# Mixture-of-experts stage: first choices, then second choices, added into the output by the scatter

## The chip, the cores and the metric

The kernel runs on one core of one Trainium2 chip. The metric is the device time of one execution in microseconds (us), as the median of a few runs. The engines are called by their names in the profile: PE (TensorE, the matrix engine, with PEld for its weight loads), DVE (VectorE), ACT (ScalarE), POOL (GpSimd) and SP (SyncE, which issues DMAs).

## The reference, cut to what matters

64 sequences of 128 tokens with 128 features (`x`) go through a gated cross-attention to 77 context rows each, and then through a mixture of 8 experts of which each token uses 2:

```python
x = x + tanh(g_xattn) * attention(layernorm(x), ctx_768, Wq, Wk, Wv, Wo)   # 16 heads of 8
h = layernorm(x)
scores = softmax(h @ Wg)                          # 8 experts
top, idx = top_k(scores, 2)
top = top / (top.sum(-1) + 1e-8)
gate, value = h @ W11[e], h @ W12[e]              # 128 -> 256
expert_out[e] = (gate * sigmoid(gate) * value) @ W2[e]
x = x + tanh(g_ffn) * sum_k top[k] * expert_out[idx[k]]
```

All is float32. There are 8192 tokens, so 16384 pairs of token and expert.

## The kernel before

**Stage 1, attention.** One step per sequence. All engines run the same list of steps, skewed by lags (`s.has(-8)` is the part that works for the sequence eight steps back), through a helper `run` that writes out the first and the last steps and puts the middle ones in a hardware loop of four steps. Semaphores tie the engines together; `need(engine, step, signal, lag)` is a wait. The order of the instructions on each engine is written by hand. In a step PE computes scores, then keys, values and queries of a later sequence (L625 to L628), then transposes the probabilities (L639), multiplies them with the values (L673, L678), and ends with the output projection, the router's logits and four small products (L690 to L697) whose end is the signal `wo_done`. DVE begins a step when that signal has come: it adds the attention to `x_all` (L742), copies logits and counts out of PSUM (`lrt`, L750, 24 columns), then does the row numbers (`dest`, L760), statistics, top 8 (L766), the maximum of the scores (L820) and its subtraction (L828). ACT takes the exponential of the probabilities (L537) and most PSUM copies. POOL spreads keys and values, computes `rstd` and `shift` (L469, L472), the row of each pair in its expert's list (`row8`, `prow`, `nextrow`, L478 to L491), and issues two indirect DMAs (L495) that scatter the normalised token and its number, a row of 132 numbers, to `expert_in` in DRAM. The rows of one expert lie together there, first and second choices mixed. ACT also keeps the eight best logits of each token (`m8_all`, L572).

**Tables.** DVE then turns the eight counts into a table of 135 tiles of 128 rows, each with its expert and first row (L862 to L896), while SP writes padding rows behind each expert's list. The exponentials of the gates are computed here for all tokens at once (L579).

**Stage 2, experts.** One step per tile. SP loads a tile (`xe`, L957), five steps ahead. PE transposes it (L1003), multiplies it with the expert's first weights (L1010), and two steps later with the second (L1021). ACT and DVE do the gated activation; DVE copies the result to a ring of four buffers `ye` (L1062), once the scatter that used that buffer four tiles ago has landed:

```python
dve.wait_ge(y_out[s.slot(-2)], (s.turn(-6) + 1) * 16)
need(dve, s, y_done)
dve.tensor_copy(out=ye[:, s.slot(-2), :], in_=ps_y[:, s.par(0), 0:D])
```

POOL copies the tile's destination rows (`to`, L968), and one step later issues the indirect DMA of the tile before (L972) from `ye` to `expert_out` in DRAM, a row of 128 numbers for each pair. The steps are written out up to tile 15, loop from 16 to 127 in turns of sixteen, and are written out again from 128 on.

**Stage 3, gathering.** In 16 chunks of four sequences, SP loads the first and the second choice's results (L1086), ACT multiplies one by its gate (L1112), DVE multiplies the other and adds `x_all` (L1124), adds the two (L1129), and SP stores the sum to `out` (L1089). Each stage is a block of its own, with all engines joined between blocks.

Of the kernel before, what the change touches and what calls it, by code (L numbers as in the profile page):

```python
# [5 lines left out]
P = 128  # L6
ALU = mybir.AluOpType
# [22 lines left out]
def flamingo_block(nc, x, ctx_in, mask, g_xattn, g_ffn, wq, wk, wv, wo, wg, w11, w12, w2, out):  # L30
# [16 lines left out]
    TILES = TOPK * NTOK // P + TILES_PAD  # L47
# [3 lines left out]
    with ExitStack() as es:  # L51
# [8 lines left out]
        m8_all = sb("m8_all", [P, NB, E])  # L60
# [12 lines left out]
        expert_in = nc.dram_tensor("expert_in", [E * SLOTS + TILES_PAD * P, ROW], F32, kind="Internal")  # L73
        expert_out = nc.dram_tensor("expert_out", [TOPK * NTOK, D], F32, kind="Internal")
# [5 lines left out]
        eoff = sb("eoff", [P, E])  # L80
        etab = sb("etab", [P, 4, E])
        eint = sb("eint", [P, 3, E], I32)
        lower = sb("lower", [P, E, E])
        iota_t = sb("iota_t", [P, TILES])
        past = sb("past", [P, TILES, E])
        pastr = sb("pastr", [P, TILES, E])
# [11 lines left out]
        gate_d = sb("gate_d", [P, NB, E])  # L98
        gate_s = sb("gate_s", [P, 3, NB])
        gate_w = sb("gate_w", [P, TOPK, NB])  # L100
# [8 lines left out]
        YR = 8  # L109
        CB = 4  # L110
        yk = sb("yk", [P, YR, TOPK, CB, D])

# [30 lines left out]
        lrt = sb("lrt", [P, 2, 3, E])  # L143
# [4 lines left out]
        nextrow = sb("nextrow", [P, E])  # L148
        row8 = sb("row8", [P, 2, E])
        prow = sb("prow", [P, 2, TOPK, E])  # L150
        dest = sb("dest", [P, 2, TOPK], U32)
# [36 lines left out]
        m8_kept = sem("m8_kept")  # L188
# [13 lines left out]
        s_gate = sem("s_gate")  # L202
        s_gate_d = sem("s_gate_d")
        s_gate_exp = sem("s_gate_exp")
# [11 lines left out]
        s_y = [sem(f"s_y{i}") for i in range(YR)]  # L216
        s_sum = sem("s_sum")
        s_out = sem("s_out")
        s_half_sum = sem("s_half_sum")
        s_scaled = sem("s_scaled")  # L220
# [16 lines left out]
        class Plan:  # L237

            def __init__(self, total, unroll, first, loop0, loop1, last):
                assert first % unroll == 0 and loop0 % unroll == 0 and loop1 % unroll == 0  # L240
                self.total, self.unroll, self.first, self.loop0, self.loop1, self.last = total, unroll, first, loop0, loop1, last
# [27 lines left out]
        def run(eng, plan, step, before_loop=lambda: None, turn=lambda j, looped: None):  # L269

            u = plan.unroll
            for s in range(plan.first, plan.loop0):
                if s % u == 0:
                    turn(s // u, False)
                step(Step(plan, s // u, s % u, False))
            before_loop()
            with eng.Fori(plan.loop0 // u, plan.loop1 // u) as j:
                turn(j, True)
                for off in range(u):
                    step(Step(plan, j, off, True))  # L280
            for s in range(plan.loop1, plan.last + 1):
                if s % u == 0:
                    turn(s // u, False)
                step(Step(plan, s // u, s % u, False))

        FIRST, LOOP0 = -UNROLL, 3 * UNROLL
        attend = Plan(NB, UNROLL, FIRST, LOOP0, NB - 2 * UNROLL, NB + 7)
        experts = Plan(TILES, 16, -16, 16, (TILES - 4) // 16 * 16, TILES + 2)
# [8 lines left out]
            m8_kept: (-6,), pick_done: (-6,), row8_done: (-7,), prow_done: (-7,), next_done: (-7,), dest_done: (-8,),  # L297
# [34 lines left out]
        with ExitStack() as ps_es:  # L332
# [9 lines left out]

            @block.sync
            def _(sp):
# [18 lines left out]
                for k in range(TILES_PAD):  # L363
                    sp.dma_start(expert_in[E * SLOTS + k * P:E * SLOTS + (k + 1) * P, :], padrow[:, :]).then_inc(s_tail, 16)

                sp.wait_ge(s_tab, TAB_TAIL)
                _, ends = nc.values_load_multi_w_load_instructions(
                    eint[0:1, 0, :], engines=[mybir.EngineType.SP], min_val=0, max_val=E * SLOTS - P,
                    skip_runtime_bounds_check_because="an expert has at most NTOK rows of its NTOK + P")
                for row in ends:  # L370
                    sp.dma_start(expert_in[bass.ds(row, P), :], padrow[:, :]).then_inc(s_tail, 16)
                sp.wait_ge(s_tail, (TILES_PAD + E) * 16)

            @block.gpsimd
            def _(pool):
# [39 lines left out]
                def constants_of_routing():  # L415
# [5 lines left out]
                    pool.memset(turn_add[:, :], UNROLL)  # L421
# [4 lines left out]
                    for rows_of in (nextrow, eoff):  # L426
                        pool.iota(rows_of[:, :], pattern=[[SLOTS, E]], base=0, channel_multiplier=0,
                                  allow_small_or_imprecise_dtypes=True)
                    pool.iota(iota_e[:, :, :], pattern=[[0, TOPK], [1, E]], base=0, channel_multiplier=0,
                              allow_small_or_imprecise_dtypes=True)  # L430
                    pool.iota(iota_t[:, :], pattern=[[1, TILES]], base=0, channel_multiplier=0,
                              allow_small_or_imprecise_dtypes=True)
                    pool.wait_ge(const_pool, VALUES + 3)
# [6 lines left out]
                    for r in range(UNROLL):  # L440
                        last = pool.iota(pay[:, r, :, D:D + 1].bitcast(I32), pattern=[[NTOK, TOPK]], base=r - UNROLL,
                                         channel_multiplier=NB, allow_small_or_imprecise_dtypes=True)
# [634 lines left out]
        with nc.Block() as block:  # L1077
            def chunk(t, j):
                return t[:, bass.ds(j * CB, CB), :]
# [80 lines left out]
```

## Time and profile before

| | us |
|---|---|
| median of 3 runs | 733.69 (731.85 to 734.36) |
| the profiled execution | 739.4 |
| its span, first to last instruction | 737.6 |
| attention stage, till its last indirect DMA is issued | 0 to 474 |
| tables, block change, first tiles' load | 474 to 481 |
| expert stage, first transpose to last scatter's issue | 481 to 696 |
| gathering stage, first load to the end | 700 to 738 |

The profile was taken of one execution, whose own time is above the median. "Busy" is time in which an engine executes; DMA issues, waits and branches don't count. In the timelines each row begins with the start in us from the span's start, then the duration in us, the engine and the line of the kernel; the bracket at its end says how long the engine had been idle and what ended that.

### The profile page before, as it was taken

To read this page: it belongs to the slowest core of one execution; us is meant where nothing else is said; L and a number is where in the kernel's file an instruction comes from. 1 tells how busy PE (TensorE), PEld (TensorE's weight loads), DVE (VectorE), ACT (ScalarE), POOL (GpSimd) and SP (SyncE) were. 2 spreads that over 40 slices of the span, in tenths; PEclk is the share of its full clock that TensorE was granted. 3 is DMA by queue.
4 is the path that set the end of the run, shared out by engine and by line. 5 is a ranking of instruction groups with operands and counts; after the bars stand their busy time and mean duration, and the time that the engine had idled before them with its cause. 6 is when DMAs were issued, how large, how long until landed. Compare 5 with 4: busy or idle time off the path is not lost. (4 is left out here: it accounts for less than half of the span.)

```text
span 737.6 us, 21569 instructions
## 1 busy us (share of the span) xinstructions
PE 632.2 (86%) x5915; PEld 587.1 (80%) x5916; DVE 584.3 (79%) x1890; ACT 424.2 (58%) x1051; POOL 508.8 (69%) x973
## 2 busy tenths in 40 slices
PE   3999999999999999999999972089999999999300
PEld 2788999999999999999999972089999999998300
DVE  4777999999999999999999962556787788775277
ACT  3455777777777777777777752134444444444164
POOL 5442677777777777777777767537888888878600
PEclk9987999999999999999999995589999999999755
DMA  8900011111111111111111000123333333332099
GB/s 223 292 18 12 29 40 37 37 34 38 38 38 38 34 34 38 33 38 38 38 38 32 24 23 31 55 66 86 89 84 88 91 88 89 86 83 81 29 338 345
DMA packets 60552, 54.76 MB, mean 74 GB/s; under 512 B 9262, under 2 KB 51059, under 8 KB 60513
## 3 DMA queue, kind: packets, MB, share of 16 engines
q1 hardware_dynamic: 44496, 30.31, 14.7%
q0 software_dynamic: 8416, 17.06, 6.9%
q10 hardware_dynamic: 7600, 6.93, 3.4%
q8 instruction: 18, 0.29, 0.2%
q14 instruction: 22, 0.17, 0.1%
HBM read 32.01 MB, written 22.71 MB: 74 GB/s over the span
## 5 line engine op out<-in xcount | busy, mean ns | idle before, releaser
L495 POOL DMA_INDIRECT expert_in<-pay,dest x128 | 130.2, 1018 | 53.2 <-issue 52.5
L972 POOL DMA_INDIRECT expert_out<-ye,to x135 | 136.2, 1009 | 31.5 <-POOL to L968 18.9
L1010 PE MATMUL ps_h<-xeT,w1e 128*128 128x128 f32 x1080 | 145.8, 278 | 0.4 <-issue 0.4
L1010 PEld LDWEIGHTS ps_h<-xeT,w1e 128*128 128x128 f32 x1080 | 132.9, 194 | 2.7 <-issue 2.0
L673 PE MATMUL ps_ao<-vbd,probT 128*128 128x54 f32 x1024 | 124.6, 276 | 0.0
L673 PEld LDWEIGHTS ps_ao<-vbd,probT 128*128 128x128 f32 x1024 | 121.5, 195 | 1.4 <-ACT probT L546 0.2
L989 ACT ACTIVATE sg<-ps_h 128x256 f32<-128x256 f32 x135 | 51.9, 384 | 89.2 <-PE ps_h L1010 89.2
L828 DVE TENSOR_TENSOR prob<-ps_s,smax 128x1024 f32<-128x1024 f32 (+1 forms) x128 | 96.4, 794 | 2.2
L543 ACT ACTIVATE vkq<-ps_t 128x461 f32<-128x461 f32 x64 | 35.7, 557 | 107.7 <-PE ps_t L628 97.6
L1055 DVE TENSOR_TENSOR ff<-sg,ps_h 128x256 f32<-128x256 f32 x135 | 56.9, 421 | 48.5 <-ACT sg L989 36.2
L820 DVE TENSOR_REDUCE smax<-ps_s 128x16 f32<-128x1232 f32 x64 | 91.5, 1430 | 2.6 <-PE ps_s L616 2.6
L1021 PE MATMUL ps_y<-w_s,ff 128*128 x540 | 83.1, 277 | 1.6 <-DVE ff L1055 1.6
L1069 DVE TENSOR_SCALAR w1e<-w_s 128x512 f32 x135 | 77.1, 572 | 5.0 <-PE ps_h L1010 3.1
L537 ACT ACTIVATE prob<-prob 128x1232 f32<-128x1232 f32 x64 | 77.9, 1217 | 0.1
L469 POOL TENSOR_TENSOR rstd<-vare,neg_half 128x2 f32<-128x2 f32 x71 | 50.8, 715 | 34.0 <-DVE vare L806 33.9
L1021 PEld LDWEIGHTS ps_y<-w_s,ff 128*128 128x128 f32 x540 | 71.1, 192 | 3.0 <-issue 2.8
L984 ACT ACTIVATE xeT<-ps_x 128x128 f32<-128x128 f32 x135 | 37.5, 278 | 43.6 <-PE ps_x L1003 43.2
L329 POOL TENSOR_TENSOR kbd<-kq_low,khead 128x308 fp32r<-128x308 f32 x64 | 46.6, 728 | 22.7 <-DVE kq_low L843 21.5
L1003 PE MATMUL ps_x<-ident,xe 128*128 128x128 f32 x135 | 37.9, 281 | 23.9 <-DMA xe<-expert_in 23.7
L968 POOL TENSOR_TENSOR to<-xe,no_row 128x1 uint32<-128x1 uint32 x135 | 34.4, 255 | 20.2 <-DVE ye L1062 17.4
L611 PE MATMUL ps_s<-mask_b,first_b 128*128 (+1 forms) x256 | 46.3, 303 | 1.6 <-DVE kbd L329 0.9
L1062 DVE COPY ye<-ps_y 128x128 f32<-128x128 f32 x135 | 38.4, 285 | 7.1 <-DMA expert_out<-ye,to 6.3
(145 smaller groups left out, 1521.7 us busy)
## 6 DMA issues: line engine op xcount, KB each, us to landing
xe<-expert_in SPq DMA_DIRECT2D x135, 66.0 KB
yk<-expert_out SPq DMA_DIRECT2D x32, 256.0 KB, 6.0
ctxT<-in_ctx ACTq DMA_DIRECT2D x64, 96.0 KB, 1.9
out<-x_all SPq DMA_DIRECT2D x16, 256.0 KB, 6.3
expert_out<-ye,to POOLq DMA_INDIRECT x135
w_s<-in_L_ffn_W SPq DMA_DIRECT2D x2, 1024.0 KB, 10.6
expert_in<-pay,dest POOLq DMA_INDIRECT x128, 2.4
w_s<-in_L_ffn_W SPq DMA_DIRECT2D x8, 128.0 KB, 5.8
```

Of the source, the lines that this page charges most:

```text
L469: pool.tensor_tensor(out=rstd[:, k, :], in0=vare[:, k, :], in1=neg_half[:, :], op=ALU.pow).then_inc(rstd_done, 1)
L495: pool.indirect_dma_start(out=expert_in[:, :], out_offset=bass.IndirectOffsetOnAxis(ap=dest[:, s.par(-8), c:c + 1], axis=0), in_=pay[:, s. ...
L537: act.activation(prob[:, s.par(-1), :], prob[:, s.par(-1), :], ACT.Exp).then_inc(exp_done, 1)
L673: pe.matmul(ps_o[:, :, 2 * c * VW:2 * (c + 1) * VW], probT[:, c * P:(c + 1) * P], vb[:, 0, 2 * c:2 * c + 2, :].rearrange("p h d -> p (h d) ...
L820: dve.tensor_reduce(out=smax[:, s.par(0), :].rearrange("p (g h) -> p g h", g=GROUPS), in_=sc, axis=AX_X, op=ALU.max).then_inc(max_done, 1)
L828: last = dve.tensor_tensor(out=part, in0=sc[:, :, :, lo:hi], in1=top.to_broadcast([P, GROUPS, HPG, hi - lo]), op=ALU.subtract)
L972: pool.indirect_dma_start(out=expert_out[:, :], out_offset=bass.IndirectOffsetOnAxis(ap=to[:, s.slot(-3), :], axis=0), in_=ye[:, s.slot(-3 ...
L989: act.activation(sg[:, s.par(0), :], ps_h[:, s.slot(0), 0:I], ACT.Silu).then_inc(silu_done, 1)
L1010: last = pe.matmul(ps_h[:, s.slot(0), c * P:(c + 1) * P], w1e[:, s.slot(0), c * P:(c + 1) * P], xeT[:, s.slot(0), :], start=True, stop=True)
L1021: last = pe.matmul(ps_y[:, s.par(0), 0:D], ff[:, s.slot(-2), c * P:(c + 1) * P], w2_s[:, bass.ds(e, 1), c, :].rearrange("p a n -> p (a n)" ...
L1055: dve.tensor_tensor(out=ff[:, s.slot(0), :], in0=sg[:, s.par(0), :], in1=ps_h[:, s.slot(0), I:2 * I], op=ALU.mult).then_inc(f_done, 1)
L1069: dve.tensor_scalar(out=w1e[:, s.slot(2), :], in0=w1_s[:, bass.ds(e, 1), :].rearrange("p a n -> p (a n)"), scalar1=1.0, scalar2=None, op0= ...
```

## The change

- The two choices get lists of their own: `expert_in` has two halves, and the counts, row numbers and tables have a second index for the choice. In the small products that count (L697) one matmul with 16 columns takes the place of two with 8 that were summed, so four become two, and the copy `lrt` has 40 columns for 24.
- Each half has 64 + 7 tiles, so there are 142 tiles for 135. All tiles of first choices come ahead of all tiles of second ones.
- The gates are computed per sequence in stage 1 and travel as one more number in the scattered row: POOL subtracts the maximum (`gate_sub`), ACT takes the exponential with its sum and adds two numbers up in two small operations (`gate_exp`, `gate_sum`, `gate_den`), DVE takes the reciprocal at the start of the next step, behind `lrt` (`gate_inv`), and ACT writes the two gates into the row, ahead of its exponential of the probabilities (`gate_done`). ACT's copy to `m8_all` goes. `dest` has four buffers for two.
- SP stores `x_all` of each sequence to `out` in stage 1. In stage 2 the copy `ye` multiplies by the gate, and the indirect DMA adds its rows to `out`. Ahead of the first scatter of second choices POOL waits for all scatters of first choices. The steps 64 to 79 are written out, between two loops.
- Stage 3 is gone, and so is the gates' computation at the start of stage 2. SP and ACT share the padding rows.

```diff
-    TILES = TOPK * NTOK // P + TILES_PAD
+    TP = NTOK // P + TILES_PAD
+    TILES = TOPK * TP
...
+        experts = Plan(TILES, 16, -16, ((16, middle), (middle + 16, (TILES - 4) // 16 * 16)), TILES + 2)
...  SP, stage 1
+                    if s.has(-4):
+                        need(sp, s, x1_done, -1)
+                        sp.dma_start(to_out.rearrange("a t d -> (a t) d"), rows(x_all, s, -4)).then_inc(s_out, 16)
...  POOL, stage 1, between shift and row8
+                        need(pool, s, max8_done, -1)
+                        need(pool, s, gate_exp, -2)
+                        pool.tensor_tensor(out=gate_d[:, k, :], in0=m8[:, k, :], in1=m8[:, k, 0:1].to_broadcast([P, E]),
+                                           op=ALU.subtract).then_inc(gate_sub, 1)
...
                         need(pool, s, dest_done)
+                        need(pool, s, gate_done)
...  ACT, stage 1, behind xn1 and ahead of the exponential of prob
+                    if s.has(-8):
+                        need(act, s, gate_inv)
+                        act.activation(pay[:, s.slot(-8), :, D + 1], gate_e[:, s.par(-8), 0:TOPK], ACT.Copy,
+                                       scale=gate_r[:, s.par(-8):s.par(-8) + 1]).then_inc(gate_done, 1)
...  ACT, stage 1, behind pay
-                        act.activation(rows(m8_all, s, -6), m8[:, s.par(-6), :], ACT.Copy).then_inc(m8_kept, 1)
+                        act.activation(gate_e[:, k, :], gate_d[:, k, :], ACT.Exp, accum_out=gate_s[:, k, 0:1]).then_inc(gate_exp, 1)
+                        act.activation(gate_s[:, k, 1:2], gate_s[:, k, 0:1], ACT.Identity, bias=gate_e[:, k, 0:1],
+                                       scale=GATE_EPS).then_inc(gate_sum, 1)
+                        act.activation(gate_s[:, k, 2:3], gate_s[:, k, 1:2], ACT.Identity, bias=gate_e[:, k, 1:2],
+                                       scale=1.0).then_inc(gate_den, 1)
...  DVE, stage 1, between lrt and dest
+                        need(dve, s, gate_den, -1)
+                        need(dve, s, gate_done, -2)
+                        dve.reciprocal(out=gate_r[:, k:k + 1], in_=gate_s[:, k, 2:3]).then_inc(gate_inv, 1)
...
-                        if s.looped or s.has(-10):
-                            dve.wait_ge(scat[s.slot(-10)], (s.turn(-10) + 1) * (TOPK * 16))
+                        if s.looped or s.has(-12):
+                            dve.wait_ge(scat[s.slot(-12)], (s.turn(-12) + 1) * (TOPK * 16))
...  POOL, stage 2
-                        pool.indirect_dma_start(out=expert_out[:, :], ..., bounds_check=TOPK * NTOK - 1, ...)
+                        if s.at(TP + 3):
+                            for r in range(4):
+                                pool.wait_ge(y_out[r], (TP - r + 3) // 4 * 16)
+                        pool.indirect_dma_start(out=out.rearrange("b t d -> (b t) d"), ..., bounds_check=NTOK - 1,
+                                                oob_is_err=False, compute_op=ALU.add).then_inc(y_out[s.slot(-3)], 16)
...  DVE, stage 2
-                        dve.tensor_copy(out=ye[:, s.slot(-2), :], in_=ps_y[:, s.par(0), 0:D]).then_inc(y_copied, 1)
+                        dve.tensor_scalar(out=ye[:, s.slot(-2), :], in0=ps_y[:, s.par(0), 0:D], scalar1=xe[:, s.slot(-2, 8), D + 1:D + 2],
+                                          scalar2=gains[:, 1:2], op0=ALU.mult, op1=ALU.mult).then_inc(y_copied, 1)
...  stage 3 (L1079 to L1129) removed
```

## Rows read from the trace of the kernel before

**Rows 1.** The page: span, and each engine's busy time.

```profile
span 737.6 us, 21569 instructions
PE 632.2 (86%) x5915; PEld 587.1 (80%) x5916; DVE 584.3 (79%) x1890; ACT 424.2 (58%) x1051; POOL 508.8 (69%) x973
```

**Rows 2.** Timeline of POOL, its last scatter in stage 2.

```profile
695.29 0.98 POOL L972 DMA_INDIRECT expert_out<-ye,to  x1 [0.30 <-issue]
```

**Rows 3.** Timeline of one tile of the expert loop, all engines.

```profile
585.28 0.27 PE L1003 MATMUL ps_x<-ident,xe 128*128 128x128 f32 x1
...
585.79 0.28 DVE L1062 COPY ye<-ps_y 128x128 f32<-128x128 f32 x1
...
586.33 0.27 POOL L968 TENSOR_TENSOR to<-xe,no_row 128x1 uint32<-128x1 uint32 x1
...
586.73 0.27 PE L1003 MATMUL ps_x<-ident,xe 128*128 128x128 f32 x1
...
586.86 1.00 POOL L972 DMA_INDIRECT expert_out<-ye,to  x1 [0.26 <-POOL to L968]
```

**Rows 4.** Scattered rows of stage 1, from issue to landing.

```profile
DMA to landing us min/median/max: 2.3/2.4/3.4
```

**Rows 5.** The page's DMA issues: count, KB each, us to landing.

```profile
ctxT<-in_ctx ACTq DMA_DIRECT2D x64, 96.0 KB, 1.9
```

**Rows 6.** DMA queues from 580 to 640 us: packets, MB, share of 16 engines.

```profile
q1 hardware_dynamic: 5781, 2.72, 20.1%
q0 software_dynamic: 1280, 2.54, 12.2%
```

**Rows 7.** Timeline of PE where the expert loop is left.

```profile
667.32 0.33 PE L1003 MATMUL ps_x<-ident,xe 128*128 128x128 f32 x1 [1.70 <-DMA xe<-expert_in]
```

**Rows 8.** Timeline of PE in one step of the attention loop.

```profile
250.52 0.19 PE L697 MATMUL ps_bw<-pick,ustri 128*128 128x8 bf16 x2
250.57 0.19 PE L697 MATMUL ps_bw<-pick,ones_b 128*128 128x8 bf16 x2
...
252.88 0.60 PE L639 MATMUL ps_ao<-ident,prob 128*128 128x128 f32 x4
```

**Rows 9.** Timeline of DVE in the same step.

```profile
250.91 0.35 DVE L742 SCALAR_TENSOR_TENSOR x_all<-ps_bw,gains,x_all 128x128 f32 x1 [0.17 <-PE ps_bw L697]
251.18 0.17 DVE L750 COPY lrt<-ps_bw 128x24 f32<-128x24 f32 x1
251.38 0.17 DVE L760 TENSOR_REDUCE dest<-prow 128x2 uint32<-128x16 f32 x1
```

**Rows 10.** Timeline of ACT in the same step.

```profile
250.39 1.22 ACT L537 ACTIVATE prob<-prob 128x1232 f32<-128x1232 f32 x1
253.09 0.56 ACT L543 ACTIVATE vkq<-ps_t 128x461 f32<-128x461 f32 x1 [1.48 <-PE ps_t L628]
```

**Rows 11.** Timeline of POOL in the step before.

```profile
246.87 0.72 POOL L469 TENSOR_TENSOR rstd<-vare,neg_half 128x2 f32<-128x2 f32 x1 [0.19 <-DVE vare L806]
247.67 0.19 POOL L472 TENSOR_TENSOR shift<-neg_mean,rstd 128x2 f32<-128x2 f32 x1
247.82 0.20 POOL L478 TENSOR_TENSOR row<-lrt,nextrow 128x8 f32<-128x8 f32 x1
```

**Rows 12.** Groups by line: count, busy us, mean ns, idle before.

```profile
L776 DVE RECIPROCAL rden<-ps_ao 128x16 f32<-128x16 f32 x64 | 15.4, 241 | 0.0
L572 ACT ACTIVATE m_all<-m 128x8 f32 (+1 forms) x64 | 14.7, 232 | 0.0
...
L877 DVE TENSOR_TENSOR pastr<-past,etab 128x1080 f32<-128x1080 f32 x1 | 1.3, 1285 | 0.0
...
L1043 DVE RECIPROCAL gate_s<-gate_s 128x64 f32<-128x64 f32 x1 | 0.6, 553 | 0.0
```

**Rows 13.** Timeline of POOL behind the last tiles of stage 2.

```profile
690.85 0.21 POOL L968 TENSOR_TENSOR to<-xe,no_row 128x1 uint32<-128x1 uint32 x1
...
692.23 0.22 POOL L968 TENSOR_TENSOR to<-xe,no_row 128x1 uint32<-128x1 uint32 x1
```

More of the change, by code:

```diff
@@ L59, in flamingo_block @@
         x_all = sb("x_all", [P, NB, D])
-        m8_all = sb("m8_all", [P, NB, E])
         wq_s = sb("wq_s", [P, D])
@@ L237, in flamingo_block, with __init__ @@
         class Plan:
-            def __init__(self, total, unroll, first, loop0, loop1, last):
-                assert first % unroll == 0 and loop0 % unroll == 0 and loop1 % unroll == 0
-                self.total, self.unroll, self.first, self.loop0, self.loop1, self.last = total, unroll, first, loop0, loop1, last
+            def __init__(self, total, unroll, first, loops, last):
+                assert first % unroll == 0 and all(n % unroll == 0 for loop in loops for n in loop)
+                self.total, self.unroll, self.first, self.loops, self.last = total, unroll, first, loops, last
         class Step:
@@ L271, in run, with straight @@
             u = plan.unroll
[L272 to L284, printed above, removed]
+            def straight(lo, hi):
+                for s in range(lo, hi):
+                    if s % u == 0:
+                        turn(s // u, False)
+                    step(Step(plan, s // u, s % u, False))
+            done = plan.first
+            for loop0, loop1 in plan.loops:
+                straight(done, loop0)
+                if done == plan.first:
+                    before_loop()
+                with eng.Fori(loop0 // u, loop1 // u) as j:
+                    turn(j, True)
+                    for off in range(u):
+                        step(Step(plan, j, off, True))
+                done = loop1
+            straight(done, plan.last + 1)
         FIRST, LOOP0 = -UNROLL, 3 * UNROLL
-        attend = Plan(NB, UNROLL, FIRST, LOOP0, NB - 2 * UNROLL, NB + 7)
-        experts = Plan(TILES, 16, -16, 16, (TILES - 4) // 16 * 16, TILES + 2)
+        attend = Plan(NB, UNROLL, FIRST, ((LOOP0, NB - 2 * UNROLL),), NB + 7)
+        middle = TP // 16 * 16
+        experts = Plan(TILES, 16, -16, ((16, middle), (middle + 16, (TILES - 4) // 16 * 16)), TILES + 2)
         LAGS = {
@@ L341, in flamingo_block, with pad_tails @@
             block = ps_es.enter_context(nc.Block())
+            def pad_tails(eng, h):
+                eng.wait_ge(s_tab, TAB_TAIL)
+                _, ends = nc.values_load_multi_w_load_instructions(
+                    eint[0:1, 0, h, :], engines=[(mybir.EngineType.SP, mybir.EngineType.Activation)[h]],
+                    min_val=0, max_val=TOPK * HALF - P,
+                    skip_runtime_bounds_check_because="an expert has at most NTOK rows of its NTOK + P")
+                for row in ends:
+                    eng.dma_start(expert_in[bass.ds(row, P), :], padrow[:, :]).then_inc(s_tail, 16)
             @block.sync
@@ L362, in _, with step @@
                 sp.wait_ge(s_pad, 1)
[L363 to L372, printed above, removed]
+                for h in range(TOPK):
+                    for k in range(TILES_PAD):
+                        at = h * HALF + E * SLOTS + k * P
+                        sp.dma_start(expert_in[at:at + P, :], padrow[:, :]).then_inc(s_tail, 16)
+                def step(s):
+                    if s.has(-4):
+                        need(sp, s, x1_done, -1)
+                        to_out = out[bass.ds(s.n(-4), 1), :, :] if s.looped else out[s.n(-4):s.n(-3), :, :]
+                        sp.dma_start(to_out.rearrange("a t d -> (a t) d"), rows(x_all, s, -4)).then_inc(s_out, 16)
+                run(sp, attend, step)
+                pad_tails(sp, 0)
+                sp.wait_ge(s_tail, TOPK * (TILES_PAD + E) * 16)
             @block.gpsimd
@@ new lines, in _ @@
+                link(dve.tensor_scalar(out=eint[:, 2, :, :], in0=eint[:, 1, :, :], scalar1=7, scalar2=None, op0=ALU.arith_shift_right))
+                link(dve.tensor_copy(out=etab[:, 1, :, :], in_=eint[:, 2, :, :]))
+                for h in range(TOPK):
+                    n_j = etab[:, 1, h, :].unsqueeze(1).to_broadcast([P, E, E])
+                    last = dve.tensor_tensor(out=past[:, h, 0:E, :], in0=n_j, in1=lower[:, :, :], op=ALU.mult)
+                link(last)
+                for h in range(TOPK):
+                    dve.tensor_reduce(out=etab[:, 2, h, :], in_=past[:, h, 0:E, :], axis=AX_X, op=ALU.add)
```

212 lines of the change are left out of this document (75 added, 137 removed).

## The prediction

> **What bounds the kernel now.** I read the page first, then the slices, then the timelines of each engine in the middle of each stage, and last the waits. The page shows PE as the busiest engine, with DVE close behind and POOL at 69% [rows 1]. That average hides three stages. In stage 1 PE has no gap, and a step takes 6.38 us (PE's L639 of two steps in a row starts at 246.50 and 252.88 us, [rows 8] has the second). But the others are near: DVE idles 0.17 us per step before L742 [rows 9], POOL 0.19 us before L469 [rows 11], and only ACT has real room, 1.48 us before L543 [rows 10]. In stage 2 PE again has no gap: a tile takes 586.73 - 585.28 = 1.45 us [rows 3]. POOL's own pace, seen where PE no longer holds it back, is 692.23 - 690.85 = 1.38 us per tile [rows 13], so it has 0.07 us of room. In stage 3 PE is idle; the stage is loads, small multiplications and stores.
>
> **What goes.** After the last scatter is issued at 695.29 us the kernel runs until 737.6 us [rows 1, 2]. With the change the last scatter's landing is the end. If it lands 3.4 us after its issue (below), the end comes at 698.7 us, and 38.9 us are gone. The gates' computation at the head of stage 2 goes too, but it lies beside the load of the first tile, so I give it nothing.
>
> **Seven tiles more.** 7 x 1.45 = 10.2 us [rows 3], all on PE's path.
>
> **The adding scatter.** This is the dear unknown. It can cost in two places.
>
> First the landing. DVE may write a `ye` buffer again when the scatter of four tiles earlier has landed. The scatter of tile n is issued when POOL has seen tile n+1's copy: copy at 585.79 us, the `to` at 586.33, the next scatter at 586.86 us, of the tile before it [rows 3]. With no other wait between them the issue could come 0.28 (copy) + 0.05 (signal) + 0.27 (`to`) + 0.16 (gap) = 0.76 us after the copy of tile n+1 starts. So if L is the time from issue to landing, copy(n+4) = copy(n+1) + 0.76 + L, and the period cannot be below (0.76 + L)/3. At 1.45 us it allows L = 3.59 us. A plain scatter of the same row size lands in 2.4 us as the median, 3.4 at most [rows 4], so 1.2 us of extra latency cost nothing, and each us beyond costs 0.33 us per tile, times 142. An adding scatter must fetch the old row from DRAM before it writes. From below the fetch costs 0 (read together with `ye`). From above it costs a whole load from DRAM, 1.9 us [rows 5], and L is 4.3. In those 1.9 us there are issue, transfer of 96 KB and completion, which a scatter already pays once; so I take about half, 1.0 us, and L = 3.4: hidden, with 0.2 us to spare.
>
> The Trainium skill (DMA: Bandwidth & Descriptors, Rules for kernel authors) says that an accumulating DMA reads its destination and writes it later; nothing in this trace shows one. By that rule the fetch is not free, which is why I don't take the lower end.
>
> Second, POOL's issue. It is 1.00 us for 128 rows [rows 3], and POOL has 0.07 us of room. From below the form with an addition costs nothing more; from above it costs half more, 1.5 us, if reading the old row is to POOL a third address to write beside source and destination. I take nothing more, since no new index has to be worked out: the old row's address is the destination's.
>
> Third, the transfer. The scatters take 12.2% of the DMA engines' time in the loop, and the loads of tiles 20.1% [rows 6]. Doubled reads make it 24.4 + 20.1 = 45%: no bound. The Trainium skill (Collectives: The Full Stack, The bandwidth ceiling) has a reducing transfer at half the rate of a copy, since it reads two sources; by that the sum is the same 45%.
>
> **The middle of stage 2.** Where the loop is left today, PE stands 1.70 us for a late load [rows 7]. The change leaves a loop once more: 1.7 us, and about 0.5 for entering the next. POOL then waits for the landing of the last first-choice scatter, so its next comes 3.4 us behind it instead of 1.45. Queued behind that wait are the scatters, `to`, and through the ring DVE's copy and PE. Of those 2 us I count 1.8, as the ring has 0.2 to spare. Sum 4 us (2 to 8).
>
> **Attention steps.** Two small matmuls go from PE's path; a pair of them takes 250.57 - 250.52 = 0.05 us of it [rows 8]. But a new loop of waits closes. ACT's exponential of `prob` starts at 250.39 us [rows 10], before DVE has PE's signal at 250.91 us [rows 9]. With the change ACT must first write the gates, which wait for DVE's reciprocal, which comes behind L750. That reciprocal starts at 251.38 us (where L760 stands now) + 0.02 for 16 columns more, takes about 241 - 15 x 6.5 = 143 ns (the slope of 6.5 ns per column from the two reciprocals of 16 and 64 columns, [rows 12]), and ends at 251.54 us. ACT's small copy, 0.23 us by L572 [rows 12], of which 0.1 to 0.24 count before the next starts, brings the exponential to 251.68 to 251.82 us, its end 1.22 us later to 252.90 to 253.04 us, and PE's transposes of it, now at 252.88 us [rows 8], to 252.96 to 253.10 us. Since those transposes lead through the rest of PE's step to the signal that DVE waits for, this is a cycle: +0.08 to +0.22, less 0.05. POOL by itself says about the same: `gate_sub` costs 0.15 to 0.28 us (the pitch of L472 to L478 is 0.15, [rows 11]) against 0.19 us of idle time. I take +0.12 us for 60 steps, +7 us. From below 0, even -3 if ACT's copy overlaps better; from above 0.25 x 60 = +15.
> ACT's own sum grows by about 0.9 us (three small operations of 0.23 to 0.3 and the copy, less L572), which its 1.48 us of idle time hold. SP's stores of 64 KB per step lie on a queue with nothing else in it.
>
> **Between the stages.** At the end of stage 1 PE runs out of work and POOL, with its two scatters per step, is the last to finish; `gate_sub` makes seven such steps longer by 0.2, the middle of the prices above: 1.4 us. The table grows from 1080 to 1136 elements in three operations of 1.3 us [rows 12], with each of them but the last cut in two, and four small ones more: 0.8 us.
>
> **Sum.** -38.9 + 10.2 + 4 + 7 + 1.4 + 0.8 = -15.5 us against the profiled execution's 739.4, so 723.9 there. That execution is 5.7 us above the median of the runs; the same difference from 733.69 gives **718 us**. Its own range: 706 (attention -3, middle 2) to 730 (attention +15, middle 8).
>
> **Rivals.**
>
> *The landing paces stage 2, slower than before.* Place: DVE's wait ahead of `ye`. Price: with L = 4.3 us the period is (0.76 + 4.3)/3 = 1.69 us, +0.24 x 142 = +34 us, 752 us. It turns the sign where 142 tiles eat 15.5 us, so at a period of 1.56 us, L = 3.9 us. For it: the ring is just deep enough today. Against it: DVE's copy has no wait ahead of it in the loop today [rows 3], and the median landing leaves 1.2 us. Chance 0.2.
>
> *POOL's issue paces stage 2.* With an issue of 1.5 us the period is 0.38 + 1.5 = 1.88 us and the time 718 + 61 = 779; at 1.25 us it is 1.63 and 744. The sign turns at 1.18 us. Chance 0.17.
>
> *A little of either.* The period grows by 0.05 to 0.13 us: 725 to 737 us. Chance 0.13, about half of it still faster.
>
> *The forecast, hidden.* Chance 0.5.
>
> **Range and chances.** A measurement of this kernel can tell about 0.3%, 2.2 us, from no change. Faster: 0.5 + 0.07 = 0.57; same: 0.05; slower: 0.2 + 0.17 + about 0.01 = 0.38. Both signs hold much of it, so the range reaches from 707 to 765 us, which is a period of 1.78 us; above it I leave the worse half of POOL's rival and a tail of the landing's.
>
> **What would show it.** The last landing ends the span, no stage behind it. In the loops of stage 2 PE at 1.45 us per tile and POOL's L972 at 1.0 us show the forecast; DVE idle before `ye` with the DMA as releaser, in every tile, shows the first rival; POOL busy without idle and PE idle shows the second. In stage 1, PE idle before L639 with ACT's `prob` as releaser, about 0.1 us in each step, shows the cycle; if there is none and the period is 6.33, the step was wrong. What would make the prediction wrong is above all a landing over 3.9 us or an issue over 1.18 us.

## The result, and the profile after

| | before | after |
|---|---|---|
| median, us | 733.93 (4 runs) | 804.29 (4 runs, 803.46 to 805.28) |
| the profiled execution | 739.4 | 803.7 |
| its span | 737.6 | 802.0 |

The change makes the kernel slower, by a ratio of 1.0951 [1.0905, 1.0998], or 70 us. The forecast was 718 us and the range ended at 765. The span grew by 64.4 us; the profile says where. First the page of the kernel after: span and busy time of each engine, then three groups of its costliest lines, and the issues with their median time from issue to landing.

```profile
span 802.0 us, 21982 instructions
PE 673.9 (84%) x5878; PEld 604.5 (75%) x5879; DVE 564.3 (70%) x1892; ACT 471.8 (59%) x1256; POOL 618.1 (77%) x1055
...
L1020 POOL DMA_INDIRECT out<-ye,to x142 | 224.5, 1581 | 27.0 <-POOL to L1012 14.6
...
L1012 POOL TENSOR_TENSOR to<-xe,no_row 128x1 uint32<-128x1 uint32 x142 | 115.4, 812 | 19.2 <-DVE ye L1092 19.2
...
L1092 DVE TENSOR_SCALAR ye<-ps_y,xe,gains 128x128 f32<-128x128 f32 x142 | 58.0, 409 | 90.4 <-DMA out<-ye,to 89.8
...
out<-ye,to POOLq DMA_INDIRECT x142, 3.3
```

Against [rows 1], POOL is the engine that rose, from 508.8 to 618.1 us. Its scatter now takes 1.58 us as the mean where it took about 1.0 [rows 3]. DVE stands idle for 89.8 us ahead of `ye`, and the profile names the scatter's DMA as releaser. So one page shows the marks of two rivals of the prediction, the landing's and the issue's, and the tile loop must decide between them. Timeline of POOL in the loop of first choices, the rows that answer to [rows 3] and [rows 13]:

```profile
600.33 1.56 POOL L1020 DMA_INDIRECT out<-ye,to  x1 [0.16 <-POOL to L1012]
601.43 0.69 POOL L1012 TENSOR_TENSOR to<-xe,no_row 128x1 uint32<-128x1 uint32 x1
602.27 1.56 POOL L1020 DMA_INDIRECT out<-ye,to  x1 [0.16 <-POOL to L1012]
```

From scatter to scatter it is 602.27 - 600.33 = 1.94 us. The scatter takes 1.56, `to` ends 0.22 behind it (601.43 + 0.69 - 601.89, which the rounded rows make 0.23), and 0.16 pass until the next issue. `to` looks dear now (mean 0.81 us for 0.27) but most of it lies under the scatter: it begins 0.46 us before the issue's end and doesn't finish until 0.2 to 0.3 us after. In these rows POOL has no gap that waits for a copy, a landing or a tile; over the whole stage its waits for a copy come to about 5.6 us behind the first tile. Where a scatter follows a scatter with nothing between, the distance is 1.86 us; these are the last two of the kernel, and they answer to [rows 2]:

```profile
794.44 1.56 POOL L1020 DMA_INDIRECT out<-ye,to  x1 [0.16 <-POOL to L1012]
796.30 1.56 POOL L1020 DMA_INDIRECT out<-ye,to  x1 [0.30 <-issue]
```

The span, part by part. "Last row scatter" is the last indirect DMA of stage 1.

| us of the profiled executions | before | after | difference |
|---|---|---|---|
| to the last row scatter's issue | 473.02 | 482.97 | +10.0 |
| from there to the first transpose | 7.86 | 9.89 | +2.0 |
| first transpose to first result scatter | 9.69 | 10.50 | +0.8 |
| first to last result scatter | 204.7 (135 tiles) | 292.9 (142) | +88.2 |
| from there to the end | 42.3 | 5.7 | -36.6 |
| sum | | | +64.4 |

The stages of the prediction are all there; four of the five lines came within 2.5 us of it. The fourth was to be +14 and is +88. The mean distance of two scatters went from 204.7/134 = 1.528 to 292.9/141 = 2.078 us. With 1.94 us as the floor of the distance, the +88.2 split into 7 tiles x 1.94 = 13.6, 134 distances x (1.94 - 1.528) = 55.2, and 141 x (2.078 - 1.94) = 19.4 us above the floor.

The first line hides something. The profiled execution of the kernel before had a slow start: from 50 to 62 us its granted TensorE clock was 0.50, the lower of the two levels (1.2 GHz), behind a stretch from 46 to 48 us in which PE had been busy for 0.65 of 2 us. In the kernel after it was 1.00 (2.4 GHz) all through that time. The first row scatter came at 83.19 us before and at 78.25 after, and in experiment 6's `e11_before_w142`, whose stage 1 is that of the kernel before, at 77.28. So stage 1 as it is without that start got 10.0 + 4.9 = 14.9 us longer. The steps say the same. Below stand the first row scatters of two sequences that are 48 steps apart, in the kernel before and then in the kernel after: 305.41/48 = 6.36 us per step before, 318.39/48 = 6.63 after.

```profile
134.41 1.07 POOL L495 DMA_INDIRECT expert_in<-pay,dest  x1 [0.49 <-issue]
439.82 1.07 POOL L495 DMA_INDIRECT expert_in<-pay,dest  x1 [0.49 <-issue]
```

```profile
130.93 1.06 POOL L523 DMA_INDIRECT expert_in<-pay,dest  x1 [0.49 <-issue]
449.32 1.06 POOL L523 DMA_INDIRECT expert_in<-pay,dest  x1 [0.47 <-issue]
```

### The profile page after: what moved, and what is told of

It reads as the page before. It is cut to its first block and busy times, and to the rows that moved or that the text cites. A ratio compares the mean times of both kernels' runs of the same rounds, so it can differ in the third digit from the quotient of the medians.

```text
span 802.0 us, 21982 instructions
## 1 busy us (share of the span) xinstructions
PE 673.9 (84%) x5878; PEld 604.5 (75%) x5879; DVE 564.3 (70%) x1892; ACT 471.8 (59%) x1256; POOL 618.1 (77%) x1055
## 5 line engine op out<-in xcount | busy, mean ns | idle before, releaser
L1020 POOL DMA_INDIRECT out<-ye,to x142 | 224.5, 1581 | 27.0 <-POOL to L1012 14.6
L1060 PE MATMUL ps_h<-xeT,w1e 128*128 128x128 f32 x1136 | 161.7, 288 | 4.3 <-DVE w1e L1100 2.7
L1060 PEld LDWEIGHTS ps_h<-xeT,w1e 128*128 128x128 f32 x1136 | 144.0, 199 | 8.6 <-ACT xeT L1034 4.3
L1012 POOL TENSOR_TENSOR to<-xe,no_row 128x1 uint32<-128x1 uint32 x142 | 115.4, 812 | 19.2 <-DVE ye L1092 19.2
L1092 DVE TENSOR_SCALAR ye<-ps_y,xe,gains 128x128 f32<-128x128 f32 x142 | 58.0, 409 | 90.4 <-DMA out<-ye,to 89.8
L1053 PE MATMUL ps_x<-ident,xe 128*128 128x128 f32 x142 | 44.9, 317 | 67.7 <-DMA xe<-expert_in 66.4
L1071 PE MATMUL ps_y<-w_s,ff 128*128 x568 | 89.8, 282 | 1.8 <-DVE ye L1092 1.3
L1053 PEld LDWEIGHTS ps_x<-ident,xe 128*128 128x128 f32 x142 | 20.7, 145 | 83.2 <-issue 64.3
L1100 DVE TENSOR_SCALAR w1e<-w_s 128x512 f32 x142 | 60.8, 429 | 8.6 <-PEq L336 4.3
L677 PE MATMUL ps_ao<-ident,prob 128*128 128x128 f32 x256 | 42.0, 287 | 12.1 <-ACT prob L569 8.8
```

What stands on the lines that cost most here:

```text
L1012: pool.tensor_tensor(out=to[:, s.slot(-2), :], in0=xe[:, s.slot(-2, 8), D:D + 1].bitcast(U32), in1=no_row[:, :], op=ALU.add).then_inc(to_d ...
L1020: pool.indirect_dma_start(out=out.rearrange("b t d -> (b t) d"), out_offset=bass.IndirectOffsetOnAxis(ap=to[:, s.slot(-3), :], axis=0), in ...
L1053: pe.transpose(ps_x[:, s.par(0), 0:P], xe[:, s.slot(2, 8), 0:D], ident[:, :]).then_inc(xe_done, 1)
L1060: last = pe.matmul(ps_h[:, s.slot(0), c * P:(c + 1) * P], w1e[:, s.slot(0), c * P:(c + 1) * P], xeT[:, s.slot(0), :], start=True, stop=True)
L1071: last = pe.matmul(ps_y[:, s.par(0), 0:D], ff[:, s.slot(-2), c * P:(c + 1) * P], w2_s[:, bass.ds(e, 1), c, :].rearrange("p a n -> p (a n)" ...
L1100: dve.tensor_scalar(out=w1e[:, s.slot(2), :], in0=w1_s[:, bass.ds(e, 1), :].rearrange("p a n -> p (a n)"), scalar1=1.0, scalar2=None, op0= ...
```

## The experiments

Each kernel was timed beside the kernel before on the same chip. All ratios are to the kernel before, with a 95% interval.

**1. The change without the addition** (`e1_plain`: the later of two rows for a token overwrites the earlier, so the sum is left out).

```diff
-     oob_is_err=False, compute_op=ALU.add).then_inc(y_out[s.slot(-3)], 16)
+     oob_is_err=False).then_inc(y_out[s.slot(-3)], 16)
```

> The changed kernel with a plain scatter in stage 2 (the results overwrite the rows of out, so the sum with x and with the other choice is left out). Theory A (POOL's longer issue of the adding scatter sets the pace): the issue goes back to 1.0 us, `to` to 0.27 us, a tile to 1.45 to 1.53 us, and the time falls by 0.55 x 142 = 78 us to 726. Rival B (the landing of the adding scatter sets the pace through the ring of four): the same fall. Rival C (something else of the change, as the multiplication by the gate in DVE's copy, the order of tiles or the written-out middle): no fall, about 800.

Measured: 743.95 us (738.67 to 749.34), 1.0138 [1.0063, 1.0213]. One word of the kernel is worth 60 of the 70 us. The duration of the scatter, by the minimum, median and maximum in ns of its 142 issues, kernel after and then this one:

```profile
L1020 POOL DMA_INDIRECT out<-ye,to x142: 1557/1559/1810, 503.4 to 796.3; - x142
```

```profile
L1020 POOL DMA_INDIRECT out<-ye,to x142: 983/997/1184, 505.5 to 736.1; - x142
```

In the kernel after the minimum and the median agree, and the first scatter behind the wait in the middle of stage 2, with no other on its way, takes 1.56 us too (the row at 651.55 below). So it isn't scatters waiting in the DMA queue that make the issue long.

But the time came out 18 us above what I expected, and stage 2 has a mean distance of 1.635 us though the median is 1.45. Something other than the addition costs here, and experiment 6 comes back to it.

**2. The addition alone, in the kernel before** (`e2_before_add`: results as before, one row per pair, into rows set to zero in stage 1).

```diff
-     oob_is_err=False).then_inc(y_out[s.slot(-3)], 16)
+     oob_is_err=False, compute_op=ALU.add).then_inc(y_out[s.slot(-3)], 16)
```

> The kernel before with the adding scatter alone, into expert_out, which SP fills with zeros in stage 1. Theory A and rival B: a tile of stage 2 takes about 2.08 us for 1.53, +74 us, 808 us, with the issue at 1.56 us. Rival C: no more than 740 us.

Measured: 806.36 us, 1.0961 [1.0907, 1.1016]. The addition without the rest of the change costs 71.5 us, as much as the whole change does. The same view of its scatter, then its waits (us in total, times, longest):

```profile
L977 POOL DMA_INDIRECT expert_out<-ye,to x135: 1557/1559/1785, 487.4 to 763.5; - x135
```

```profile
DVE ye L1067 <- DMA expert_out<-ye,to: 121.3, 125, 1.8
```

In this kernel each row of the destination is added to once and DVE's copy is the one of the kernel before. So two additions into one row, the order of choices, the wait between them and the multiplication in the copy have no part in it.

**3. Twice the ring** (`e3_ring8`: `ye`, `to` and the semaphores `y_out` eight deep for four). It tells landing from issue: a late landing is hidden by a deeper ring, a slow issue isn't.

```diff
-        ye = sb("ye", [P, 4, D])
+        ye = sb("ye", [P, 8, D])
...
-                            dve.wait_ge(y_out[s.slot(-2)], (s.turn(-6) + 1) * 16)
+                            dve.wait_ge(y_out[s.slot(-2, 8)], (s.turn(-10, 8) + 1) * 16)
```

> The changed kernel with eight buffers and semaphores in the ring of ye and to for four. Theory A: the distance between two issues keeps its floor of 1.94 us (1.56 issue + 0.22 to + 0.16 gap), DVE's waits ahead of ye go, and the time falls by 0 to 20 us (the mean distance now is 2.08). Rival B: the distance falls to PE's 1.45 to 1.53 us and the time to about 726.

Measured: 795.6 us (793.49 to 798.17), 1.0837 [1.0787, 1.0887]. DVE's 89.8 us of waiting for landings are gone altogether; the only wait left at its line is this one:

```profile
DVE ye L1092 <- PE ps_y L1071: 0.9, 1, 0.9
```

Yet of the 70 us only 8.7 went. The median distance of the scatters is 1.94 us (2.00 with four buffers), the mean 2.009 (2.078). So the large wait in the page after was mostly a queue behind POOL: the copy waits for a landing, the landing for its issue, and the issue for the scatters ahead of it. What four buffers instead of eight cost is the difference of the means, (2.078 - 2.009) x 141 = 9.7 us.

**4. Half the rows** (`e4_half_rows`: the adding scatter moves rows 0 to 63 of each tile; the other results are left out. `e9_plain_half`: the same without the addition, in the kernel of experiment 6).

```diff
-     out_offset=bass.IndirectOffsetOnAxis(ap=to[:, s.slot(-3), :], axis=0),
-     in_=ye[:, s.slot(-3), :], ...
+     out_offset=bass.IndirectOffsetOnAxis(ap=to[0:P // 2, s.slot(-3), :], axis=0),
+     in_=ye[0:P // 2, s.slot(-3), :], ...
```

> The changed kernel whose adding scatter takes only the first 64 of a tile's 128 rows (the results of the others are left out). Theory A: the issue gets shorter, to between 0.78 us (all by rows) and 1.3 us (half of it fixed); at 1.06 us or less PE sets the pace again, 1.45 to 1.53 us per tile and about 730 us; at 1.3 us the distance is 1.68 us and the time about 750. Rival B: the landing of half the rows is little shorter, and the pace stays near 2 us, the time at 790 or more.

> The plain-scatter form with the wider table, whose scatter takes only the first 64 of 128 rows (the other results are left out). With the adding scatter half the rows took 1.41 us for 1.56, so 1.26 us are fixed there. If the addition's price of 0.56 us is a fixed one, half the rows of the plain scatter take 0.8 to 0.9 us; if the plain form has nearly no fixed part, they take 0.5 us and the price at 64 rows is 0.9.

Measured: adding 782.4 us (2 runs), 1.064 [1.0522, 1.0758]; plain 726.86 us (1 run, the kernel before at 733.92). Both expectations for the adding kernel, an issue of 1.3 us at most with the time at 750, and a pace that stays near 2 us with the time at 790, missed: the issue takes 1.41 us and the median distance is 1.81, which is close to 1.41 + 0.38. The pace followed the issue, and the issue hardly followed the rows. The issues, adding and then plain:

```profile
L1020 POOL DMA_INDIRECT out<-ye,to x142: 1402/1408/1905, 502.5 to 777.4; - x142
```

```profile
L1020 POOL DMA_INDIRECT out<-ye,to x142: 904/904/1124, 503.8 to 721.2; - x142
```

The addition costs 1.559 - 0.997 = 0.56 us with 128 rows and 1.408 - 0.904 = 0.50 us with 64. It is for the larger part a price per issue, not per row: rows 64 to 127 cost 0.15 us when adding and 0.09 when not. So smaller scatters would not win it back. The Trainium skill (DMA: Bandwidth & Descriptors, SWDGE vs HWDGE vs iDMA) has GpSimd itself compute the descriptors of such a DMA, a pair for each operation. That the issue keeps POOL busy for 0.90 to 1.56 us agrees with it. A price of the addition that went by the rows would have halved here, and 0.50 of the 0.56 us stayed.

**5. ACT's gates behind the exponential** (`e5_gate_late`), for the cycle in stage 1.

```diff
+                    if s.has(-1):
+                        need(act, s, sub_done, -1)
+                        act.activation(prob[:, s.par(-1), :], prob[:, s.par(-1), :], ACT.Exp).then_inc(exp_done, 1)
                     if s.has(-8):
                         need(act, s, gate_inv)
                         act.activation(pay[:, s.slot(-8), :, D + 1], ...).then_inc(gate_done, 1)
-                    if s.has(-1):
-                        ...  (the three lines above)
```

> The changed kernel with ACT's write of the gates behind its exponential of prob, not ahead of it. If the new loop of waits (DVE's reciprocal, ACT's gates, exponential, PE's transposes) makes the 10 us that stage 1 is longer, stage 1 gets 6 to 8 us shorter and a step 6.38 to 6.42 us; if POOL's gate_sub or SP's stores make them, stage 1 stays as it is (within 2 us).

Measured: 795.04 us (793.39 to 803.79), 1.0869 [1.0795, 1.0943]. The last row scatter is issued at 474.81 us; it was 482.97 in the kernel after and 473.02 before. So stage 1 is 8.2 us shorter by this order alone. By the same two scatters as above a step takes 311.31/48 = 6.49 us here, where 6.38 to 6.42 was expected:

```profile
129.87 1.06 POOL L523 DMA_INDIRECT expert_in<-pay,dest  x1 [0.49 <-issue]
441.18 1.06 POOL L523 DMA_INDIRECT expert_in<-pay,dest  x1 [0.47 <-issue]
```

The order explains 0.15 of the 0.27 us per step. The other 0.12 stays open: the runs don't separate `gate_sub`, ACT's other new operations and SP's stores. PE's waits for the exponential, in the kernel after and then in this one:

```profile
PEld ps_ao L677 <- ACT prob L569: 14.5, 46, 2.3
PE ps_ao L677 <- ACT prob L569: 8.8, 14, 2.3
```

```profile
PEld ps_ao L677 <- ACT prob L565: 2.8, 2, 1.9
```

And one step of the kernel after, as a timeline. The reader is to follow the chain DVE reciprocal, ACT gate write, ACT exponential, PE's transposes:

```profile
245.82 0.35 DVE L774 SCALAR_TENSOR_TENSOR x_all<-ps_bw,gains,x_all 128x128 f32 x1 [0.45 <-PE ps_bw L734]
...
246.31 0.16 DVE L791 RECIPROCAL gate_r<-gate_s 128x1 f32<-128x1 f32 x1
246.51 0.30 ACT L565 ACTIVATE pay<-gate_e,gate_r 128x2 f32<-128x2 f32 x1
246.71 1.21 ACT L569 ACTIVATE prob<-prob 128x1232 f32<-128x1232 f32 x1
...
247.98 0.42 PEld L677 LDWEIGHTS ps_ao<-ident,prob 128*128 128x128 f32 x4 [0.23 <-ACT prob L569]
```

**6. Where the table's numbers lie** (`e7_plain_w151`: experiment 1 with the table's rows 151 numbers wide in SBUF, the last nine unused; `e11_before_w142`: the kernel before with rows of 142 numbers for 135; `e12_after_w151`: the kernel after with 151). In a loop SP reads the first rows of 16 tiles from `tile_i` into registers, once per turn. Experiment 1 showed PE waiting once in each turn of 16 tiles for a late load, as here at the first transpose of a turn:

```profile
554.41 0.32 PE L1053 MATMUL ps_x<-ident,xe 128*128 128x128 f32 x1 [1.31 <-DMA xe<-expert_in]
```

The read itself, by minimum, median and maximum in ns, in the kernel before, then after:

```profile
L941 SPq TENSOR_LOAD <-tile_i x10: 477/973/1077, 477.5 to 679.2; - x10
```

```profile
L985 SPq TENSOR_LOAD <-tile_i x10: 1082/3356/3474, 489.6 to 760.8; - x10
```

The same 16 numbers take 3.36 us for 0.97. The number of tiles changed from 135 to 142, and with it where in a partition's row the numbers of one turn begin.

```diff
-        tile_i = sb("tile_i", [P, 4, TILES], I32)
+        tile_i = sb("tile_i", [P, 4, 151], I32)[:, :, 0:TILES]
```

> The plain-scatter form of the changed kernel (its output leaves out the sum, as there) with the rows of the table tile_i 151 numbers wide for 142. The 16 row numbers that SP reads once per turn of the loop then lie at the same distance from a multiple of 64 bytes as in the kernel before (560 for 588 bytes into the row of the table). Theory D (SP's read of the table, 3.4 us for 1.0, is slow by where its numbers lie, and makes PE wait for xe once per turn): the reads take 1.0 us, PE's waits in the loops go, and the time falls from 744 by 8 turns x 1.5 us = 12 us, to 730 to 734. Rival (the read is slow for another reason, as the larger row numbers or SP's longer program): nothing changes.

> The kernel before with the rows of tile_i 142 numbers wide for 135 and nothing else. Theory D: SP's reads take 3.4 us for 1.0, PE waits 1.3 us or so for xe in each of seven turns, and the time is 8 to 12 us longer, about 744. Rival: no change.

> The changed kernel, whole, with the rows of tile_i 151 numbers wide for 142 and nothing else. SP's reads of the table fall from 3.4 to 1.0 us. If POOL's issue hides PE's waits for late loads fully, the time stays at 804; if a late load holds up the copy of its tile and so POOL, it falls by up to 8 us, to 796. Distances between issues of 2.3 to 3.3 us at the turns of sixteen tiles would shorten.

Measured: without the addition and 151 wide 730.25 us (10 runs), 0.9959 [0.9924, 0.9993], 13.7 us less than experiment 1. The kernel before, 142 wide: 745.77 us, 1.014 [1.0059, 1.022], 11.8 us more. The kernel after, 151 wide: 803.65 us, 1.0927 [1.0851, 1.1003], no change from its 804.29. The reads of the first two:

```profile
L985 SPq TENSOR_LOAD <-tile_i x10: 782/983/1100, 491.7 to 696.9; - x10
```

```profile
L941 SPq TENSOR_LOAD <-tile_i x10: 470/3322/3532, 474.7 to 687.6; - x10
```

So a slow read costs 12 to 14 us where PE sets the pace, seen both ways, and nothing that the times can tell where POOL does. In the kernel after it shows only at the loops' exits, where distances of two scatters of 2.59, 2.69 and 3.27 us fall to 1.95, 1.95 and 2.25 with the wide table. The loop's reads begin 560 bytes behind the table's start for a width of 135, 588 for 142 and 624 for 151, each plus a multiple of 64; the second is slow. The widening also moves what lies behind the table in SBUF, which these reads don't touch. Which rule of position decides wasn't settled.

**7. The change as good as the runs allow** (`e8_best_add`: the kernel after with the late gates, the ring of eight and the width of 151), and **first choices without the addition** (`e6_first_plain`: the kernel after with a plain scatter for tiles 0 to 60; `e10_first_plain`: the same in `e8_best_add`; `x` is then missing from the sums). The last two ask whether it would do to add the second choices alone.

```diff
+     FIRST_LOOP[0] = loop0 == 16        (in the helper `run`, ahead of each hardware loop)
...
+     first = FIRST_LOOP[0] if s.j.__class__ is not int else s.j < middle // 16
+     how = {} if first else dict(compute_op=ALU.add)
...
-     oob_is_err=False, compute_op=ALU.add).then_inc(y_out[s.slot(-3)], 16)
+     oob_is_err=False, **how).then_inc(y_out[s.slot(-3)], 16)
```

> The changed kernel with plain scatters for the tiles 0 to 60 and adding ones for the 81 others (the first tiles' results overwrite x, whose sum is left out). Theory A: the first 61 tiles run at 1.45 to 1.53 us, the others at 2.08, so the time falls by 61 x 0.57 = 35 us to 769: adding for the second choices alone still costs more than the gathering stage did. Another outcome, pace 2.08 from the start, would say that the pace is not the issue's.

> The changed kernel, whole, with the gates written behind the exponential, eight buffers in the ring, and the table 151 wide. Theory A (POOL's issue) leaves it a floor of 1.94 us per tile: -9 for the gates, -8 for the ring, and 0 to -8 for the table, since PE's waits for xe are hidden by POOL where they don't hold POOL up: 780 to 787 us, still slower than before. If SP's late loads and not POOL set the mean distance of 2.0, it would fall further, toward 1.94 x 142.

> The kernel of the run beside it, with plain scatters for the tiles 0 to 60 (their results overwrite x, whose sum is left out). A bound for a design that adds for second choices alone: 61 x 0.5 = 30 us less than the run beside it, 750 to 757 us, which would still be slower than before.

Measured: `e6_first_plain` 776.08 us (2 runs), 1.0554 [1.045, 1.0658]; `e8_best_add` 781.58 us (780.71 to 783.82), 1.0635 [1.0554, 1.0716]; `e10_first_plain` 756.24 us (2 runs), 1.0294 [1.0193, 1.0395]. The first is 7 us above its expectation, as its plain tiles run at a mean of 1.62 us with the slow read. In `e10_first_plain` the pace changes where the kind of scatter does: tiles 0 to 60 have a mean distance of 1.52 us, those from 61 on 1.99. In `e8_best_add` the mean distance is 1.974 us, all but at the floor, and DVE waits for no landing. This is the best version of the whole change that I found, and it stays 6% above the kernel before. Adding 81 tiles instead of 142 is 3% above it. No version with the sum beat the kernel before. `e7_plain_w151` did by 0.4%, and the single run of `e9_plain_half` by 7 us, and these leave the sum or half of the rows out.

## Why the prediction was wrong

**The step that failed** is "Second, POOL's issue", where the text says "I take nothing more, since no new index has to be worked out". The addition was given 0 there, with an upper end of 1.5 us for the whole issue; the issue takes 1.56 us, 0.56 above the plain one and just above that end. The rival that followed from the upper end had the right mechanism and the right formula: 0.38 + issue, so 0.38 + 1.56 = 1.94 us, which is the measured distance (1.56 + 0.22 + 0.16). That the upper end lay so near is luck: its reason, one more address to write beside source and destination, would make a price that goes by the rows, and experiment 4 shows one that is mostly fixed. What POOL does in the 0.56 us stays open. The 0 rested on an argument (no new index) that no row supported. POOL had 0.07 us of room per tile by my own reading, so almost any price of an issue decided the sign, and the chance of 0.17 was too low for it. That rival's 779 us lack 25 us of the result: 142 x (1.94 - 1.88) = 8.5 from the issue above its end, 9.7 from the ring (experiment 3), 6.5 from the attention steps, 2.0 between the stages and 2.3 at the end, less 5.2, as the rest of the time above the floor came out shorter than it had counted (292.9 - 8.5 - 9.7 against 204.7 + 10.2 + 4 + 61). The last us isn't accounted for. Both signs that the prediction had named for its rivals were there, and only POOL's was true: DVE waited for landings ahead of `ye` 96 times, behind a POOL without idle time.

**The landing** was sized well: L = 3.4 us was taken and 3.3 measured, where a plain scatter had 2.4 [rows 4]. By its formula, (0.76 + 3.3)/3 = 1.35 us, it should cost nothing at a pace of 1.94; with the ring of four it costs 9.7 us all the same (experiment 3). With four buffers 70 of the 141 distances lie above 2.0 us, with eight 23. DVE's wait for the landing stands ahead of its other work for the next tiles, which may be how a wait that POOL has time for still reaches POOL; that isn't shown. At 1.45 us per tile this rival was never put to the test, since POOL can't issue adding scatters at that pace.

**The transfer** was sized wrongly, without a result. The queues of the kernel after from 600 to 660 us answer to [rows 6]; columns as there, then the issues in the window.

```profile
q0 software_dynamic: 4047, 1.58, 30.8%
q1 hardware_dynamic: 4072, 1.91, 14.3%
...
out<-ye,to POOLq DMA_INDIRECT x29, 3.4
```

A scatter takes 0.308 x 16 x 60/29 = 10.2 us of DMA engine time. Before, with 40 scatters in as long a window, it took 0.122 x 16 x 60/40 = 2.9 us [rows 6]. I had doubled the share; it is 3.5 times per scatter, in 140 packets for 32. The Trainium skill (Collectives: The Full Stack, The bandwidth ceiling) has, for a collective, the second read of a reducing transfer as the reason for half the rate of a copy. By this trace the rate is less than a third for such scattered rows. At 1.45 us per tile that would be 44 + 20 = 64%, still no bound.

**The seven tiles** and **the middle**. The tiles cost 13.6 us and not 10.2, as POOL's pace took the place of PE's. The middle was put at 4 us (2 to 8). POOL there, at the first loop's exit and at the wait for all first choices:

```profile
635.24 1.56 POOL L1020 DMA_INDIRECT out<-ye,to  x1 [0.45 <-issue]
637.83 1.56 POOL L1020 DMA_INDIRECT out<-ye,to  x1 [0.49 <-issue]
...
647.93 1.56 POOL L1020 DMA_INDIRECT out<-ye,to  x1 [0.16 <-issue]
651.55 1.56 POOL L1020 DMA_INDIRECT out<-ye,to  x1 [1.84 <-DVE ye L1092]
```

The exit costs 2.59 - 1.94 = 0.65, which goes with the slow read (1.95 in `e12_after_w151`), and the wait 3.62 - 1.94 = 1.7 us, for which 1.8 was counted; the bracket of the last row names DVE's copy, but POOL waits there for the landings of first choices. Both together are below the 4 us. With a plain scatter and the fast read (`e7_plain_w151`) the exit's distance is 1.48 us and the wait costs 3.07 - 1.45 = 1.6; the 21 distances around the middle (from scatter 60 to 81) are together 4.2 us above 1.45 each. So the 4 us were about right as a sum, and the part for leaving the loop was not.

**The attention steps** were right in cause and too small in size: +0.12 us per step was taken, 0.25 at most, and +0.27 measured (6.36 to 6.63). For the stage +7 and 1.4 at its end were forecast and +14.9 came, as worked out under the table; that the table's +10.0 lies near 8.4 is luck, for the kernel before had its slow start in it. The new cycle is there: 0.15 us of the 0.27 go with the order of two ACT operations (experiment 5). The reciprocal took 0.16 us for the 0.14 worked out, and ACT's gate write delays the exponential by 0.20 us, within my 0.1 to 0.24. The exponential with its sum comes as two instructions, which I hadn't counted; whether it is part of the open 0.12 us isn't shown:

```profile
244.31 0.22 ACT L606 ACTIVATION_READ_ACCUMULATOR gate_e<-gate_d 128x1 f32 x1
```

**Between the stages** +2.0 us came for 0.8: the table is longer by 0.67 us (8.03 to 8.70), SP's first read of it takes the same (1.08 us in both), and the other 1.3 us aren't placed. From the table's end to that read 2.0 us pass before and 3.4 after. **The end** gave back 36.6 us for 38.9, as the last instruction ends 5.7 us behind the last issue.

**What no step had** is SP's read of the table. It cost nothing in the kernel after, but would have made the forecast's own world 12 to 14 us slower: with a plain scatter in place of the adding one, 744 us (experiment 1) was the time, not 718, and so even then not faster than before (1.0138 [1.0063, 1.0213]). With the read fast it is 730 us, still 12 above 718 and within 1% of the kernel before (0.9959). These 12 us are terms: against the sum, 8.7 more in stage 1 (from its first row scatter on), 1.7 more to the first result scatter and 1.8 more at the end, less 0.6 between the result scatters. The 5.7 us that I took off to come from the profiled execution to the median were right, being the slow start described under the table.

## What to carry to other kernels

Before work is moved into a DMA that another engine issues, compare the issuing engine's own pace with the tile's, and give an unknown form of the issue a price (this one cost half more); with 0.07 us of room, a free issue is a claim that needs a row. When a term is read as the difference of two profiled executions, compare their granted clocks stretch by stretch first: here one slow start hid 5 us of a term. A large wait behind a ring of buffers doesn't say that the landing is slow: look at whether the engine that issues has any idle time, or deepen the ring once. And when a size changes, look again at every small read by position, since 142 for 135 numbers in a row of the table alone cost 12 us (experiment 6, `e11_before_w142`).

## What the runs showed of the hardware

- An indirect DMA with an addition takes POOL 1.56 us to issue for 128 rows of 512 bytes where the plain one takes 1.00; with 64 rows it is 1.41 and 0.90. The surcharge is mostly fixed.
- It lands 3.3 us after its issue (2.4 for the plain ones of stage 1) and takes 10.2 us of DMA engine time where the plain one takes 2.9.
- The small POOL operation `to`, 0.27 us long in the kernel before, starts some 0.5 us before the end of the adding issue ahead of it and ends about 0.22 us after that end, so it shows as 0.69 us and more. These are the profile's spans; the distance from issue to issue is the surer number.
- SP's read of 16 numbers from SBUF takes 0.97 or 3.4 us, by the place at which they lie (experiment 6).
- With the granted TensorE clock at 0.50 from 50 to 62 us, the first row scatter came 5.9 us later than in another kernel with the same stage 1 (83.19 against 77.28).
- ACT's sum along a row costs an instruction of its own, 0.22 us.
